# Expert choice on 128 partitions, expert sums in two short products, identity products at a norm, and a factor moved into a difference

**Profile.** The page is one execution under the profiler, slowest core; times in us unless marked ns, Lnnn a source line. Parts: engine busy times, 40 slices in busy tenths (PEclk is TensorE's granted clock), DMA queues, the critical chain, the costliest instruction groups (busy, mean ns, idle before and its releaser), DMA issues.

```text
span 852.6 us, 15847 instructions
## 1 busy us (share of the span) xinstructions
PE 770.8 (90%) x6391; PEld 679.6 (80%) x6391; DVE 478.3 (56%) x957; ACT 373.5 (44%) x844; POOL 323.0 (38%) x280
## 2 busy tenths in 40 slices
PE   6889886986999999999998999999999999999457
PEld 4666655764789999999996577699999999997345
DVE  0363559979385333333245966475565757554875
ACT  0131228834047566666532279644544454423120
POOL 0530010799054444444401843354444544302430
PEclk9997997998989999999998999989999999999659
DMA  9700040000001551222004000103222322000000
GB/s 333 251 1 1 1 194 4 1 0 1 1 0 61 194 222 64 99 100 98 3 23 200 1 2 2 55 3 105 98 76 88 130 81 75 1 2 0 4 3 27
DMA packets 13286, 55.49 MB, mean 65 GB/s; under 512 B 2752, under 2 KB 4498, under 8 KB 9246
## 3 DMA queue, kind: packets, MB, share of 16 engines
q1 hardware_dynamic: 13214, 54.49, 17.4%
HBM read 53.90 MB, written 0.58 MB: 64 GB/s over the span
## 4 chain that ended last, share of the span: by engine, by line
PE 72%; DVE 14%; POOL 8%; ACT 3%; issue 2%; DMA 1%; SPq 0%; DVEq 0%; POOLq 0%; ACTq 0%
PE PS L454 68%; POOL bc L1065 4%; POOL bc L1064 3%; PE PS L816 1%; PE PS L659 1%; DVE bc L1674 1%; POOL rstd L1019 1%; DVE xn L1473 1%; PE PS L471 1%; DVE st L1452 1%; DVE bc L1732 1%; DVE bc L1955 1%; DVE h L1552 1%; DVE bc L1965 1%; ACT xT L1161 1%
## 5 line engine op out<-in xcount | busy, mean ns | idle before, releaser
L454 PE MATMUL PS<-bc_r 128*128 128x272 f32 x1568 | 308.8, 290 | 1.5 <-DVE w_in L1890 1.5
L454 PEld LDWEIGHTS PS<-bc_r 128*128 128x128 f32 x1568 | 252.1, 189 | 2.9 <-POOL ring_r L1105 1.4
L454 PE MATMUL PS<-bc_r,ring_r 128*128 128x272 f32 x784 | 225.6, 290 | 0.0
L454 PE MATMUL PS<-bc 32*32 32x68 f32 (+12 forms) x2006 | 147.8, 314 | 32.9 <-DVE bc L1983 14.6
L454 PEld LDWEIGHTS PS<-bc 32*32 32x32 f32 (+9 forms) x2006 | 102.5, 150 | 70.5 <-DVE bc L1983 16.3
L454 PEld LDWEIGHTS PS<-bc_r,ring_r 128*128 128x128 f32 x784 | 148.8, 190 | 0.0
L1077 POOL TENSOR_TENSOR ring_r<-ring,bc_r 128x512 fp32r<-128x512 f32 x64 | 86.6, 1357 | 96.5 <-ACT bc_r L1286 93.7
L1105 POOL TENSOR_TENSOR ring_r<-ring,bc_r 128x768 fp32r<-128x768 f32 x44 | 82.2, 1870 | 102.4 <-ACT bc_r L1375 98.9
L1773 DVE TENSOR_TENSOR bc_r<-w_in,bc_r 128x544 fp32r<-128x544 f32 x64 | 47.3, 742 | 117.8 <-ACT bc_r L1308 117.6
L454 PE MATMUL PS<-ring_r,bc_r 128*128 128x272 f32 x512 | 100.8, 292 | 1.6 <-ACT bc_r L1308 1.6
L1019 POOL TENSOR_TENSOR rstd<-var,cst 119x3 f32<-119x3 f32 (+3 forms) x16 | 14.1, 898 | 194.4 <-DVE var L1459 166.7
(11 more groups left out here) (256 smaller groups left out, 1024.7 us busy)
## 6 DMA issues: line engine op xcount, KB each, us to landing
ring<-ws_dram SPq DMA_DIRECT2D x11, 1536.0 KB, 6.8
ring<-ws_dram SPq DMA_DIRECT2D x16, 1024.0 KB, 4.9
bc<-w_cat_dram SPq DMA_DIRECT2D x1, 3080.0 KB, 14.0
bc<-weight_row SPq DMA_DIRECT2D x8, 272.0 KB, 5.3
bc<-w_o_dram SPq DMA_DIRECT2D x2, 1024.0 KB, 13.2
ring<-w_all_dram SPq DMA_DIRECT2D x8, 256.0 KB, 5.6
bc<-patches_dram SPq DMA_DIRECT2D x6, 272.0 KB, 4.2
w_in<-w_in_dram SPq DMA_DIRECT2D x1, 1024.0 KB, 5.8
```

The costliest lines, as they stand in the source:

```text
L454: return nc.tensor.matmul(dst, lhsT, rhs, start=start, stop=stop)
```

**Timings so far.**

- median of three runs: 853.75 us (850.17 to 854.5)
- profiled execution: 854.93 us, span 852.6 us
- busy: TensorE products, VectorE, ScalarE, GpSimd: 770.8, 478.3, 373.5, 323.0 us
- chain that ended last: PE 72%, DVE 14%, POOL 8%, ACT 3%
- mean granted TensorE clock: 0.939 of full speed

**Reference program.**

```python
h = h + expert_choice(_layernorm(h))     # L0: each of 8 experts takes its top 2 of the 17 tokens
                                         # of each image by sigmoid(x @ Wr.T), attends among the two,
                                         # and adds gate * output back at the tokens' places
h = h + state_space(_layernorm(h))       # L1
...
# L3, differential attention, 16 heads of two maps each
attn1 = causal_attn(q1, k1, vcat, scale)
attn2 = causal_attn(q2, k2, vcat, scale)
lambda_full = lambda_1 - lambda_2 + LAMBDA_INIT
attn = attn1 - lambda_full * attn2
```

**Modification.** In expert choice the router's weights are repeated four times, so that the logits of image groups 0 to 3 fall on partitions 0, 32, 64 and 96 (32 partitions each, the 8 experts four times) in 119 columns, and those of the fifth group in 68 columns behind them. Sigmoid and top two run on 128 partitions of 187 columns. The choice is turned by products with a slice of the identity in place of transposes, and 18 identity products stand beside the choice where 40 stood. The experts' outputs `xp` and the matrix `GT` are written as fp32r; a low part of `xp` (the fp32 value less its fp32r value) is made by VectorE, and the sum over experts takes eight fp32r products per tile where it took four fp32 ones. The norm `n1` gets 11 identity products. In the differential attention the factor (minus lambda) is no longer multiplied into half of the reciprocals; it stands in the difference of the two maps.

```diff
--- before.py
+++ after.py
@@ -139,7 +139,7 @@
         w_in = sb("w_in", [KD, 8 * 128])
         w_out = sb("w_out", [INNER, D])
         m_small = sb("m_small", [INNER, 4 + 1 + 1 + STATE])
-        w_r0 = sb("w_r0", [KD, E0])
+        w_r0 = sb("w_r0", [KD, 4 * E0])
         w_r1 = sb("w_r1", [KD, E1])
         w_br = sb("w_br", [E1])
         w_b1 = sb("w_b1", [E1, F1C])
@@ -211,7 +211,9 @@
         assert f0a <= 4 * PIECE
         (G, xg, poh, qkv, prod, GT, avt, av, xp, rt), f0b = carve(
             BC, 0, [(TILES, 2 * E0 * GROUP), (KD, 2 * E0 * BATCH), (2 * E0, BATCH), (4, 450), (512,),
-                    (4, TOK), (4, 128), (4, 128), (4, D), (6, 256)])
+                    (4, TOK), (4, 128), (4, 128), (8, D), (6, 256)])
+        (GT, xp), _ = carve(BCR, TILES * 2 * E0 * GROUP + KD * 2 * E0 * BATCH + 2 * E0 * BATCH + 4 * 450 + 512,
+                            [(4, TOK), (4, 128), (4, 128), (8, D)])[0][0::3], None
         assert f0b <= HEAD + TAIL - 14544, f0b
 
         PAIR = [2 * n * TOK for n in STEPPED]
@@ -306,7 +308,7 @@
 
         NORMS = ["n0", "n0f", "n1", "n1f", "n2b", "n2", "n2f", "n3", "n3f"]
         FED = [x for x in NORMS if x != "n2"]
-        SPARE = {"n0": (7, 8), "n0f": (7, 14), "n1f": (7, 14), "n2b": (7, 14), "n2f": (5, 14), "n3": (7, 14), "n3f": (6, 12)}
+        SPARE = {"n1": (3, 11), "n0": (7, 8), "n0f": (7, 14), "n1f": (7, 14), "n2b": (7, 14), "n2f": (5, 14), "n3": (7, 14), "n3f": (6, 12)}
         MEASURED = [x for x in NORMS if x != "n2b"]
 
         def nth(L, i=0):
@@ -541,17 +543,20 @@
             if stop >= 2:
                 norm_T("n0f")
                 pe.wait_ge(sem("ld_f0"), 48)
-                for s in range(2):
+                for at, tiles in ((0, range(4)), (ROWS, [TILES - 1] * 4)):
                     for c in range(KD):
-                        last = mm(PS[0:E0, 2 + s, 0:HALF], w_r0[:, c, :], half(xT[:, c, :], s), c == 0, c == KD - 1)
+                        for z, i in enumerate(tiles):
+                            last = mm(PS[32 * z:32 * z + 32, 2, at:at + N[i]], w_r0[:, c, :],
+                                      xT[:, c, T0[i]:T0[i] + N[i]], c == 0, c == KD - 1)
                 last.then_inc(sem("f0_lg"), 1)
 
-                keep_busy(7, 40)
+                keep_busy(7, 18)
                 pe.wait_ge(sem("f0_sel"), 1)
                 for i in range(TILES):
                     for k in range(2):
-                        last = nc.tensor.transpose(PS[:N[i], 4, (2 * i + k) * E0:(2 * i + k + 1) * E0],
-                                                   sel[0:E0, k, T0[i]:T0[i] + N[i]], ident[0:E0, 0:E0])
+                        z, at = 32 * (i % 4), ROWS * (i // 4)
+                        last = mm(PS[:N[i], 4, (2 * i + k) * E0:(2 * i + k + 1) * E0],
+                                  sel[:, k, at:at + N[i]], ident[:, z:z + E0])
                 last.then_inc(sem("f0_selT"), 1)
 
                 for i in range(TILES):
@@ -587,14 +592,14 @@
                         last = mm(PS[32 * e4:32 * e4 + 32, gk, 0:D], avt[:, gk, 32 * e4:32 * e4 + 32],
                                   w_o0[:, 4 * (gk // 2) + e4, :])
                     last.then_inc(sem("f0_x"), 1)
-                pe.wait_ge(sem("f0_xp"), 4)
+                pe.wait_ge(sem("f0_xl"), 4)
                 pe.wait_ge(sem("f0_GT"), 4)
                 for i in range(TILES):
                     b = 5 + i % 3
                     if i >= 3:
                         pe.wait_ge(sem("sum_h"), nth_sum("f0", i - 3))
-                    for gk in range(4):
-                        last = mm(PS[:N[i], b, 0:D], GT[:, gk, T0[i]:T0[i] + N[i]], xp[:, gk, :], gk == 0, gk == 3)
+                    for gk in range(8):
+                        last = mm(PS[:N[i], b, 0:D], GT[:, gk % 4, T0[i]:T0[i] + N[i]], xp[:, gk, :], gk == 0, gk == 7)
                     last.then_inc(sem("sum_ps"), 1)
 
 
@@ -1186,7 +1191,7 @@
             if stop >= 2:
                 norm_T("n0f")
                 act.wait_ge(sem("f0_lg"), 1)
-                A(halves(sg)[0:E0], PS[0:E0, 2:4, 0:HALF], ACT.Sigmoid).then_inc(sem("f0_sg"), 1)
+                A(sg[:, 0:ROWS + N[-1]], PS[:, 2, 0:ROWS + N[-1]], ACT.Sigmoid).then_inc(sem("f0_sg"), 1)
                 for i in range(TILES):
                     act.wait_ge(sem("f0_g"), i + 1)
                     w = WIDTH[i]
@@ -1589,10 +1594,11 @@
 
             if stop >= 2:
                 dve.wait_ge(sem("f0_sg"), 1)
-                three = lambda a: a[0:E0].rearrange("p (b t) -> p b t", t=SEQ)
-                top2(three(sg), const("rank17")[0:E0, :], [m8[0:E0, 0, :], m8[0:E0, 1, :]], r8[0:E0, :],
+                lots = GROUP + WIDTH[-1]
+                three = lambda a: a[:, 0:lots * SEQ].rearrange("p (b t) -> p b t", t=SEQ)
+                top2(three(sg), const("rank17"), [m8[:, 0, 0:lots], m8[:, 1, 0:lots]], r8[:, 0:lots],
                      three(t8a), three(t8b), [three(sel[:, 0, :]), three(sel[:, 1, :])])
-                V.memset(r8[0:E0, 0:1], 0.0).then_inc(sem("f0_sel"), 1)
+                V.memset(r8[:, 0:1], 0.0).then_inc(sem("f0_sel"), 1)
                 dve.wait_ge(sem("f0_selT"), 1)
                 for i in range(TILES):
                     n, w = N[i], WIDTH[i]
@@ -1653,6 +1659,10 @@
                 for gk in range(4):
                     V.tensor_scalar(GT[:, gk, :], const("token"), rt[:, 0, 4 + gk:5 + gk], None, ALU.is_equal)\
                         .then_inc(sem("f0_GT"), 1)
+                for gk in range(4):
+                    dve.wait_ge(sem("f0_xp"), gk + 1)
+                    V.tensor_tensor(xp[:, 4 + gk, :], PS[:, gk, 0:D], as_f32(xp[:, gk, :]), ALU.subtract)\
+                        .then_inc(sem("f0_xl"), 1)
                 add_out("f0", [5 + i % 3 for i in range(TILES)], "n1")
                 V.memset(flag[:, 0:1], 0.0).then_inc(sem("f0_done"), 1)
 
@@ -1963,9 +1973,7 @@
                     dve.wait_ge(sem("u_p"), UNITS2 + u + 1)
                     r = rs3[:, u % 3, :]
                     link(V.tensor_reduce(r, maps(p3[:, u % 3, :]), AX.X, ALU.add))
-                    link(V.reciprocal(r, r))
-                    w = r.rearrange("p (h w) -> p h w", w=2)[:, :, 1]
-                    V.tensor_scalar(w, w, lt[:, 4:5], None, ALU.mult).then_inc(sem("a3_rs"), 1)
+                    V.reciprocal(r, r).then_inc(sem("a3_rs"), 1)
 
                 def diff3(u):
 
@@ -1975,8 +1983,9 @@
                     if u >= 2:
                         dve.wait_ge(sem("u_pt"), UNITS2 + u - 1)
                     p = p3[:, u % 3, :].rearrange("p (h w k) -> p h w k", w=2, k=SEQ)
-                    V.tensor_tensor(pd3[:, u % 2, :].rearrange("p (h k) -> p h k", k=SLOT)[:, :, 0:SEQ],
-                                    p[:, :, 0, :], p[:, :, 1, :], ALU.add).then_inc(sem("a3_pd"), 1)
+                    V.scalar_tensor_tensor(pd3[:, u % 2, :].rearrange("p (h k) -> p h k", k=SLOT)[:, :, 0:SEQ],
+                                           p[:, :, 1, :], lt[:, 4:5], p[:, :, 0, :], ALU.mult, ALU.add)\
+                        .then_inc(sem("a3_pd"), 1)
                     dve.wait_ge(sem("a3_pd"), u + 1)
                     if u >= 2:
                         dve.wait_ge(sem("a3_o"), u - 1)
@@ -2047,7 +2056,7 @@
     g["pos"] = np.concatenate([np.asarray(x["cls_tok"]).reshape(1, D), np.asarray(x["L0_tok_pos_emb"]),
                                np.zeros((1, D), np.float32), bias], 0)
     g["w_qkv0"] = np.stack([rows(x[f"L0_attn_W_{k}"], KD) for k in "qkv"], 1)
-    g["w_r0"] = rows(np.asarray(x["L0_ffn_Wr"]).T, KD)
+    g["w_r0"] = rows(np.tile(np.asarray(x["L0_ffn_Wr"]).T, (1, 4)), KD)
     cat = np.concatenate([np.asarray(x["L0_ffn_Wqkv"]), np.asarray(x["L0_ffn_Wr"])[:, :, None]], 2)
     g["w_cat"] = cat.reshape(E0, KD, 128, QKVW).transpose(2, 1, 0, 3)
     g["w_o0"] = np.asarray(x["L0_ffn_Wo"]).transpose(1, 0, 2)
```

**Outcome.** The edit saved 1.1% of the run time.

| | before | after |
|---|---|---|
| median of four runs | 854.05 us (850.17 to 854.5) | 843.91 us (842.6 to 845.11) |
| span of the profiled execution | 852.6 us | 843.2 us |
| mean granted TensorE clock | 0.939 | 0.943 |

The ratio of the means is 0.9891 with a 95% interval of 0.9857 to 0.9925: about 9.3 us less, where 8.7 us had been forecast. (The medians lie 10.1 us apart.)

What follows compares the result with a forecast made beforehand. The prediction took the time as a chain through stages, with all three places of the change on it. Its terms, -5.0 + 1.6 - 0.8 - 1.1 - 1.6 - 1.8 = -8.7 us, gave 845.0 us, range 840.5 to 849.5.

Steps and rivals of the forecast that it cites:

- The choice on 128 partitions: Expert choice, VectorE: thirteen steps fall from about 9.4 to 4.7 us; with the shorter sigmoid, 5.0 us less.
- Logits and sigmoid together: Expert choice: 16 narrow products for 4 wide ones (2.01 us) change nothing; the shorter sigmoid gives 0.3 us.
- Turning the choice by products: Expert choice: ten transposes (1.08 us) become ten full two-pass products, about 2.7 us, so 1.6 us more.
- The clock behind the choice: Products behind the choice: TensorE idles about as long, clock 0.50 again; 0.8 us credited for the chance of holding it.
- The sum over experts: Expert sum: 9.14 us becomes 7.6, bound by weight loads near 0.19 us; low part adds 0.4; 1.1 us less.
- Identity products at the norm: State-space norm: identity products keep the first projection (clock 0.56, about 3.8 us) near full speed; 1.6 us less.
- The difference: Differential attention, VectorE: 0.235 us step leaves each of eight units, fused form costs the addition's 0.437 us; 1.8 us less.

**Why the prediction was right in its total and wrong in three of its terms.**

The kernel became 9.3 us faster (ratio 0.9891, 0.9857 to 0.9925) where 8.7 us had been forecast. The main cause is two shorter stretches of expert choice: finding and turning the choice, 4.4 us less up to the first product that gathers tokens, and the sum over experts with the steps that lead to it, 4.8 us less between the two traces. Of these 4.8 us, 3.4 come from the shorter passes; the other 1.3 are a fall of the clock that the trace of before has and the change does not explain. The clock held at the state-space norm adds 1.6 us and the shorter difference 0.9 us; longer expert products take back 1.5 us. That the total was met is luck: an overlooked gain in the sum covered losses elsewhere.

- **The choice on 128 partitions** (forecast: 5.0 us less, then 1.6 us more to turn it). Right in kind. A step on 187 columns takes 0.36 us as forecast from steps of 544 and 112 columns, against 0.72, and the thirteen give 4.5 us. Logits and sigmoid together give 1.0 us more, of which the forecast had only the 0.3 us of the sigmoid: the 32 narrow passes are over after 0.85 us, before ScalarE has loaded its table (1.28 us), so the table load sets the start and no longer the 2.01 us of logits. Turning the choice by products costs 2.09 us against 1.08, 1.0 us more and not 1.6. The Trainium skill, TensorE: Matmul & The Clock Gate, Part 3 (Packing small matmuls), says that products in separate tiles of the array run concurrently. The trace agrees: 32 passes of 32 weight columns, with 119 or 68 columns of data, are busy for 0.85 us together, where one after another, at the 0.22 us that a full fp32 pass of 256 columns took, they would need about 2.6 us (an estimate from these two rows).

- **The clock behind the choice** (forecast: TensorE idles as long as before ahead of the gather products, with a credit of 0.8 us for a chance of full speed). This step failed. TensorE now idles 1.6 us before the choice is ready, against 1.1 us before; 18 identity products are too few for a choice of 4.9 us. The clock falls to half about 2.3 us after that idle time, and the gather and expert products spend about 13 us at half speed where they spent 10, so they take 17.6 us against 16.1: a loss of 1.5 us. With the choice on 8 partitions put back they took 16.2 us. With 24 identity products in place of 18 one profiled execution kept full clock throughout, took 11.9 us for the same products and 837.99 us in all; its other executions took up to 845.8 us, so the cure most likely does not hold every time. The Trainium skill, TensorE: Matmul & The Clock Gate, Part 1 (The HAM clock gate), says that the default state is throttled and that activity releases the throttle. The traces agree as far as they go: the engine was idle for 1.1 to 2.5 us shortly before every fall named here. But idle time alone does not decide it: in all eight traces TensorE idles for 1.4 us between the identity products and the last products of the experts, and the clock fell behind that in two of them (the kernel before, and the kernel after with the factor put back into the reciprocals) and stayed at 1.00 in six.

- **The sum over experts** (forecast: 1.1 us less, because one-pass products would be bound by weight loads of 0.19 us each). This is the worst-sized term: the sum ended 4.8 us earlier between the two traces, 4.1 of it in the 40 passes, which went from 9.14 to 5.01 us. The 0.19 us is how long one weight load is shown as busy, but loads overlap: the 40 loads are shown at 0.14 to 0.18 us each, 6.9 us together, and stand within the 5.01 us of the sum, and the pace is 5.01 us over 40, or 0.125 us. The trace of before already had it: in layer 1's experts a run of 24 one-pass products stands in the chain with 3.02 us, 0.126 us each. With the fp32 sum put back, at full clock, 40 passes took 8.9 us, so the pace and not the clock is the reason. From the end of the experts' projections to the end of the sum that kernel took 22.7 us and the kernel after 19.3, so the new sum is worth 3.4 us at full clock: 3.9 in the passes, less 0.5 for VectorE's low parts, four of 0.42 us. The kernel before took 24.1 us over the same stretch. The difference of 1.3 us is a second fall of its clock, just ahead of the sum (3.09 us for 32 passes that took 1.98 us at full clock, and 0.2 us at the start of the sum). It is not an effect of the change: it was absent when the new sum alone was put into the kernel before, where TensorE's work is the same up to there, and it came in the kernel with the factor put back into the reciprocals, whose expert choice is that of the kernel after. How often it comes in either kernel is not known.
  The Trainium skill, TensorE: Matmul & The Clock Gate, Back-to-back issue gap, gives 262 cycles for a warm product of 256 columns. At 2.4 GHz that is an estimate of 0.109 us; the measured pace is 0.125 us, and the measurement decides.

- **Identity products at the norm** (forecast: 1.6 us less). Right against the kernel before: the first projection's 8 passes took 2.12 us against 3.75, at clock 1.00, and the norm's transposes came no later. Their worth in the new kernel is larger. Without them the kernel took 848.15 us, and layer 1's experts started 3.9 us later, 3.3 of which arose behind the sum: the clock falls about 4 us behind the shorter sum, TensorE takes 10.4 us for four projections and VectorE waits for the last of them. That also explains 1.6 us of why the new sum alone, put into the kernel before, brought a ratio of only 0.9969 (0.9948 to 0.9991): the sum itself ended 4.7 us earlier and layer 1's experts started 3.1 us earlier.

- **The difference** (forecast: 1.8 us less, the fused form at the price of the addition). Half of it. The dropped step took 0.235 us, but the fused difference costs 0.57 us where the addition cost 0.45, so a unit went from 3.74 to 3.60 us. With the factor put back a unit took 3.74 us again.

- **What stays open.** Between the first activation of layer 1's experts and the norm of layer 3 the kernel after took 1.0 us more than the one before (511.9 against 510.95 us), with one wait for a weight transfer in its chain. The kernels of the six experiments took between 510.97 and 512.5 us there, though all run the same instructions in it. It looks like scatter between executions; its cause was not settled.

**What to carry to other kernels.**

A pace is read from the chain or from a count of passes over a stretch, not from the mean duration of one weight load: loads overlap, and the error here was 0.19 against 0.125 us on 40 passes. When a stage that identity products cover is made shorter, count them again against the new length: a gap of 1.6 us stood in front of 13 us at half clock. And two edits at one clock fall are not additive: put in alone, the faster sum was 4.7 us ahead at its own end but only 3.1 us by layer 1's experts, because no identity products behind it held the clock. Last, a stretch is compared between two traces only after their clocks: of those 4.7 us, 1.3 were a fall of the clock that happened to stand in the trace of before.

**What the runs showed of the hardware.**

- Two kernels with the same instructions up to a point need not keep the same clock up to it, even after the same idle time. Ahead of the sum over experts TensorE idled for 1.4 us in all eight traces; the clock then fell to half in two of them, for 3.4 and 6.8 us, and stayed at 1.00 in six.
- The same kernel does not always keep the same clock. With 24 identity products beside the choice the mean granted clock of its four executions lay between 0.937 and 0.954, and the time between 845.8 and 838.0 us.
- The duration shown for one weight load is not a pace: 40 loads of 0.14 to 0.18 us each, 6.9 us together, stood within a sum of 5.01 us.
- A fused multiply and add of VectorE with a scalar for each partition took 0.54 us on 272 strided columns, where the plain addition took 0.44 us; the forecast had taken them as equal.
- A table load of ScalarE (1.28 us) became the critical piece of the choice once the logits that it hides behind were shorter than it.
